# A graph-attention block on one core: the centring of the weights cut into three pieces, loads and value products reordered, deeper rings

## The chip, the cores and the metric

The kernel runs on one core of a Trainium2 chip. The metric is the device time of one execution in microseconds; lower is better. All inputs start in the chip's main memory, and the result is written there.

## The reference

64 graphs of 128 nodes with 256 features each go through two layers. All graphs share one 128 x 128 adjacency matrix.

```python
def layernorm(x):                       # over the last axis, eps 1e-5
    return (x - mean(x)) / sqrt(var(x) + 1e-5)

qkv  = (x @ w_qkv) -> q, k, v           # 8 heads of 32
attn = softmax(where(adj == 0, -inf, q @ k.T / sqrt(32)))
o    = (attn @ v) @ w_proj + b_proj
o    = o + (layernorm(o) * ln_gamma + ln_beta)
x1   = layernorm(x + o)
y    = adj @ x1
out  = layernorm(x1 + (y @ weight + bias))
```

The kernel uses that a LayerNorm removes the mean: it subtracts the row mean of `w_proj`, of `weight` and of both biases once (the centring), so that `o` and `u = x1 + y @ weight + bias` come out with mean zero where that is needed, and the factor on `o` becomes `1 + rstd * gamma`.

## The kernel before

The kernel is written for five engines by hand, each with its own instruction order and with semaphores between them. One batch is one graph. The batches go through a pipeline six iterations deep: in iteration `t` the kernel makes q or k for a coming pair of batches, scores of batch `t`, exponentials of `t` and `t-1`, transposed probabilities and attention of `t-2`, projection and first LayerNorm of `t-3`, the aggregation over the graph and the second product of `t-4`, and the last LayerNorm of `t-5`. A matrix product in good precision is three products of high and low parts (`fp32r`), so each operand is split: ScalarE copies the high part, VectorE subtracts to get the low part.

Each engine works through its queue in the order in which the code issues it. A wait written in that order (`wait_ge`) holds everything of that engine that is issued after it.

- **TensorE**, iteration `t`: second half of q or k (L461), `project` of `t-3` (L471), transposes of banks 2 and 3 of `t-2` (L482), scores of `t` (L491; the tiles of bank `j` wait for the exponentials of bank `j` of batch `t-1`), transposes of banks 0 and 1 (L500), aggregation of `t-4` (L509), value product of `t+1` (L521), first half of the next q or k (L533), attention of `t-2` (L544), the second layer's product of `t-4` (L557). Products of high and low parts are all recorded at L448.
- **ScalarE**, iteration `t`: exponentials of banks 0, 2, 1 of `t-1` (L241), the copy of q or k (L258), at `t == 1` the high parts of the centred `w_proj` and `w_gnn` (L232), copies of the transposed probabilities (L267, L278) around the output's scaling (L274), `y_t_hi` (L282), the gamma factor `gain` (L290), the copy of the values of `t+1` (L294), exponentials of bank 3 of `t`, `o_t_hi` (L299).
- **VectorE**, iteration `t`: at `t == 1` first `center_weights` (L370); then the statistics of t and u (L373 to L381) and of o (L384, L392), the inverses of the row sums (L389, L397), `x1` (L400), the masks of banks 3, 0, 1 (L356), at `t == 2` the low parts of `w_proj` and `w_gnn` (L408, L410), `y_t_lo`, the scaling of o (L417), the mask of bank 2, `t_sb` (L424), `o_t_lo`, `u_sb` (L432), and a wait for its own `t_sb` and `u_sb` (L434, L436).
- **GpSimd**: splits x for q and k (L193, L197), takes the reciprocal roots (L206, L210), normalises the probabilities (L182), adds biases (L219, L227).
- **SyncE**: all loads and stores (L138 to L168), in one queue.

`center(n, dest, rows)` (L322) is three dependent VectorE instructions: statistics, aggregate, subtract. `center_weights` (L330) does it for the two halves of `w_proj`, for `b_proj` (with four more instructions that split it in two), for `b_gnn` and for the two halves of `w_gnn`.

Of the kernel before, what the change touches and what calls it, by code (L numbers as in the profile page):

```python
# [4 lines left out]
F32 = mybir.dt.float32  # L5
# [5 lines left out]
def gnn_block_kernel(nc, x, x_t, adj, adj_cols, w_qkv, w_proj, b_proj, gamma, beta, w_gnn, b_gnn, out):  # L11

    B, N, D = x.shape
# [8 lines left out]
    HUGE = 3e38  # L24

    ctx = ExitStack()
    with ctx:
# [28 lines left out]
        x_in = sb("x_in", [128, 3, 2, D])  # L56
        xt_in = sb("xt_in", [128, 3, KC, 2, N])
        xt_hi = sb("xt_hi", [128, 3, KC, 2, N], F32R)
        xt_lo = sb("xt_lo", [128, 3, KC, 2, N], F32R)
        q_t, k_t = sb("q_t", [128, 2, KC, 2, N]), sb("k_t", [128, 2, KC, 2, N])  # L60
        v_sb = sb("v_sb", [128, 6, D])
        xb = sb("xb", [128, 4, D])

        probs = sb("probs", [128, 2, HC, KC, N])
        neg_max, row_sum, row_inv = (sb(n, [128, 2, HC, KC]) for n in ("neg_max", "row_sum", "row_inv"))
        probs_t = sb("probs_t", [128, 2, HC, KC, N])
        o_t_hi, o_t_lo = sb("o_t_hi", [128, 2, KC, N], F32R), sb("o_t_lo", [128, 2, KC, N], F32R)
        gain = sb("gain", [128, 2, D])
        t_sb = sb("t_sb", [128, 2, D])
        x1, x1_bias = sb("x1", [128, 2, D]), sb("x1_bias", [128, 2, D])  # L70
        y_t_hi, y_t_lo = sb("y_t_hi", [128, 2, KC, N], F32R), sb("y_t_lo", [128, 2, KC, N], F32R)
        u_sb = sb("u_sb", [128, 3, D])
        out_sb = sb("out_sb", [128, 4, D])

        o_raw, t_raw, u_raw = (sb(n, [128, 2, 9]) for n in ("o_raw", "t_raw", "u_raw"))
        o_mv, o_rstd = sb("o_mv", [128, 2, 2]), sb("o_rstd", [128, 2, 1])

        tu_mv, tu_rstd = sb("tu_mv", [128, 3, 2, 2]), sb("tu_rstd", [128, 3, 2, 1])
# [4 lines left out]
        xt_loaded, x_loaded = ([sem(f"{n}{i}") for i in range(3)] for n in ("xt_loaded", "x_loaded"))  # L83
        out_stored = [sem(f"out_stored{n}") for n in range(4)]
# [18 lines left out]
        o_stats, o_moments, o_rstd_made, gain_made = sem("o_stats"), sem("o_moments"), sem("o_rstd_made"), sem("gain_made")  # L103
# [11 lines left out]

        def kq_real(t):
            return 0 <= pair_of(t) < PAIRS
# [5 lines left out]
        FIRST, LAST = -6, B + 6  # L123
# [3 lines left out]
        def _(sp):  # L127
            def load_xt(p):
                sp.dma_start(xt_in[:, p % 3], x_t[p]).then_inc(xt_loaded[p % 3], 16)

            def load_x(p):
                sp.dma_start(x_in[:, p % 3], x[2 * p:2 * p + 2].rearrange("b n d -> n b d")).then_inc(x_loaded[p % 3], 16)
# [23 lines left out]

            for t in range(FIRST, LAST):
                if t % 2 == 1 and 3 <= (t + 9) // 2 < PAIRS:
                    sp.wait_ge(xt_lo_made, (t + 9) // 2 - 2)
                    load_xt((t + 9) // 2)  # L160
                if t % 2 == 1 and 3 <= (t + 3) // 2 < PAIRS:
                    sp.wait_ge(x_added, 2 * ((t + 3) // 2 - 2))
                    load_x((t + 3) // 2)
                if real(t - 6):
                    sp.wait_ge(out_made, t - 5)
                    sp.dma_start(out[t - 6], out_sb[:, (t - 6) % 4]).then_inc(out_stored[(t - 6) % 4], 16)
            for n in range(4):
                sp.wait_ge(out_stored[n], 16 * (B // 4))  # L168

        @block.gpsimd  # L170
        def _(pool):
# [7 lines left out]
            def normalise(i, b):  # L179
                p = probs[:, b % 2, 2 * i:2 * i + 2]  # L180
                pool.wait_ge(inv_made[i], b + 1)
                nc.gpsimd.tensor_tensor(  # L182
                    p, p, row_inv[:, b % 2, 2 * i:2 * i + 2, :, None].to_broadcast([128, 2, KC, N]),
                    ALU.mult).then_inc(normed[i], 1)

            for t in range(FIRST, LAST):

                if t % 2 == 1 and 0 <= (t + 5) // 2 < PAIRS:
                    p = (t + 5) // 2
                    pool.wait_ge(xt_loaded[p % 3], 16 * (p // 3 + 1))  # L190
                    if p >= 3:
                        pool.wait_ge(v_done, 2 * p - 4)
                    nc.gpsimd.tensor_copy(xt_hi[:, p % 3], xt_in[:, p % 3]).then_inc(xt_hi_made, 1)  # L193
                if t % 2 == 0 and 0 <= (t + 4) // 2 < PAIRS:
                    p = (t + 4) // 2
                    pool.wait_ge(xt_hi_made, p + 1)
                    nc.gpsimd.tensor_tensor(xt_lo[:, p % 3], xt_in[:, p % 3], xt_hi[:, p % 3].bitcast(F32),  # L197
                                            ALU.subtract).then_inc(xt_lo_made, 1)
                if 0 <= t - 4 <= B:
                    if t - 4 == 0:  # L200
                        pool.wait_ge(pool_set, 1)
                    if real(t - 4):
                        pool.wait_ge(t_moments, t - 3)
                    if real(t - 5):
                        pool.wait_ge(u_moments, t - 4)
                    nc.gpsimd.tensor_tensor(tu_rstd[:, (t - 4) % 3, :, 0], tu_mv[:, (t - 4) % 3, :, 1], minus_half[:],  # L206
                                            ALU.pow).then_inc(tu_rstd_made, 1)
                if real(t - 3):
                    pool.wait_ge(o_moments, t - 2)
                    nc.gpsimd.tensor_tensor(o_rstd[:, (t - 3) % 2], o_mv[:, (t - 3) % 2, 1:2], minus_half[:, 0:1],  # L210
                                            ALU.pow).then_inc(o_rstd_made, 1)
                if real(t - 1):
                    normalise(1, t - 1)
                    normalise(0, t - 1)
                if real(t - 4):
                    if t == 4:
                        pool.wait_ge(centered, 4)
                    pool.wait_ge(x1_made, t - 3)
                    nc.gpsimd.tensor_tensor(x1_bias[:, t % 2], x1[:, t % 2], b_gnn_c[:], ALU.add).then_inc(x1_biased, 1)  # L219
                if real(t - 1):  # L220
                    b = t - 1
                    if b == 0:
                        pool.wait_ge(beta_in, 16)
                    pool.wait_ge(x_loaded[b // 2 % 3], 16 * (b // 6 + 1))
                    if b >= 4:
                        pool.wait_ge(t_made, b - 3)
                    nc.gpsimd.tensor_tensor(xb[:, b % 4], x_in[:, b // 2 % 3, b % 2], beta_b[:], ALU.add).then_inc(x_added, 1)  # L227

        @block.scalar
        def _(act):  # L230
# [7 lines left out]
            def exps(j, b):  # L238
                act.wait_ge(masked[j], b + 1)
                for c in range(KC):  # L240
                    last = nc.scalar.activation(  # L241
                        probs[:, b % 2, j, c], s_bank[j][:, c * N:c * N + N], ACT.Exp,
                        bias=neg_max[:, b % 2, j, c:c + 1], scale=-1.0, accum_out=row_sum[:, b % 2, j, c:c + 1])
                last.then_inc(exp_done[j], 1)

            weights_high_part(1, wk_in)
            weights_high_part(0, wq_in)
            weights_high_part(2, wv_in)

            for t in range(FIRST, LAST):  # L250
                if real(t - 1):
                    exps(0, t - 1)
                    exps(2, t - 1)
                    exps(1, t - 1)
                if kq_real(t):
                    act.wait_ge(kq_done, kq_count(t))
                    dest = (k_t, q_t)[t % 2]
                    nc.scalar.activation(dest[:, pair_of(t) % 2], kq_bank[:].rearrange("p (c b n) -> p c b n", c=KC, b=2),  # L258
                                         ACT.Copy).then_inc(kq_made, 1)
                if t == 1:  # L260
                    act.wait_ge(centered, 2)
                    high_part(wproj_hi[:], wproj_c[:])
                    act.wait_ge(centered, 6)
                    high_part(wgnn_hi[:], wgnn_c[:])
                if real(t - 2):
                    act.wait_ge(pt_done[1], t - 1)
                    nc.scalar.activation(probs_t[:, t % 2, 2:4], v_bank[:].rearrange("p (j c n) -> p j c n", j=2, c=KC),  # L267
                                         ACT.Copy).then_inc(pt_made[1], 1)
                if real(t - 5):
                    b = t - 5  # L270
                    act.wait_ge(tu_rstd_made, b + 2)
                    if b >= 4:
                        act.wait_ge(out_stored[b % 4], 16 * (b // 4))
# [309 lines left out]
```

## Time and profile before

| | |
|---|---|
| Median of 3 runs | 465.31 us (465.20 to 465.61) |
| The profiled execution: its own time, its span | 465.82 us, 464.0 us |
| TensorE busy | 440.7 us, 95% of the span |
| ScalarE busy | 402.0 us, 87% |
| VectorE busy | 394.3 us, 85% |
| GpSimd busy | 356.9 us, 77% |
| Mean granted TensorE clock | 0.965 of 2.4 GHz |

All durations below come from the one profiled execution; its span runs from the first to the last instruction. The granted clock (PEclk) is 1.00 at 2.4 GHz and 0.50 at 1.2 GHz. Busy time of an engine counts its instructions, not its waits.

### The profile page before, as it was taken

Reading aid. Unit: us, or ns where it says so; the run is one execution under the profiler, and the core shown is the slowest. Engines: PE = TensorE matmul, PEld = TensorE weight load, DVE = VectorE, ACT = ScalarE, POOL = GpSimd, SP = SyncE. Lnnn points to the kernel's source line nnn. Section 1 sums busy time; section 2 is a strip of 40 time slices with the busy share of each in tenths; the row PEclk is TensorE's granted clock in tenths of the full one; section 3 lists DMA queues with packets and bytes.
Section 4 is the critical chain, followed back from the end, with each engine's and each line's share of the span. In section 5 each row is a group of like instructions: output and inputs, shape, how many; then the busy total and the mean of one; then the engine's idle time right before and its main releaser. Section 6 shows DMA issues by size and latency. Waiting matters only on the chain.

```text
span 464.0 us, 14945 instructions
## 1 busy us (share of the span) xinstructions
PE 440.7 (95%) x4824; PEld 395.2 (85%) x4824; DVE 394.3 (85%) x1957; ACT 402.0 (87%) x1542; POOL 356.9 (77%) x457
## 2 busy tenths in 40 slices
PE   7789999999999999999999999999999999999762
PEld 7678889989898989899989999898989898997651
DVE  2858989898899989998989898989999899989752
ACT  4478999999999999999999999999999999999631
POOL 4268878888888888888898888888888888767731
PEclk9859999999999999999999999999999999999975
DMA  7310121222212221221212212222122111100000
GB/s 252 112 48 23 59 72 51 66 71 66 60 41 67 69 70 49 70 70 58 57 50 70 69 52 67 69 65 62 40 69 69 47 47 47 49 14 24 23 25 23
DMA packets 24689, 27.97 MB, mean 60 GB/s; under 512 B 2210, under 2 KB 20516, under 8 KB 24612
## 3 DMA queue, kind: packets, MB, share of 16 engines
q1 hardware_dynamic: 24612, 27.01, 19.2%
q8 instruction: 40, 0.66, 0.6%
q14 instruction: 37, 0.30, 0.2%
HBM read 18.61 MB, written 8.39 MB: 58 GB/s over the span
## 4 chain that ended last, share of the span: by engine, by line
PE 87%; DVE 6%; issue 2%; ACT 2%; POOL 1%; DMA 1%; SPq 0%; POOLq 0%; DVEq 0%
PE v_bank L448 22%; PE kq_bank L448 19%; PE w_bank L448 9%; PE s_bank L491 9%; PE oy_bank L544 8%; PE kq_bank L500 8%; PE oy_bank L509 6%; PE v_bank L482 6%; PE w_bank L471 2%; DVE s_bank L356 1%; DMA wqkv<-in_L_gnn_w_qkv 1%; POOL tu_rstd L206 1%; ACT probs L241 1%; DVE u_sb L432 1%; DVE t_raw L373 1%
## 5 line engine op out<-in xcount | busy, mean ns | idle before, releaser
L241 ACT ACTIVATE probs<-s_bank,neg_max 128x128 f32<-128x128 f32 x512 | 181.1, 379 | 0.0
L356 DVE CUSTOM_DVE_ANT_0 s_bank<-s_bank,block_add 128x128 f32<-128x128 f32 x512 | 132.4, 320 | 5.8 <-PE s_bank L491 5.8
L182 POOL TENSOR_TENSOR probs<-probs,row_inv 128x512 f32<-128x512 f32 x128 | 130.5, 1041 | 7.2 <-DVE row_inv L397 7.1
L241 ACT ACTIVATION_READ_ACCUMULATOR probs<-s_bank,neg_max 128x1 f32 x512 | 112.8, 220 | 0.0
L206 POOL TENSOR_TENSOR tu_rstd<-tu_mv,minus_half 128x2 f32<-128x2 f32 x65 | 45.7, 703 | 83.7 <-DVE tu_mv L381 83.4
L356 DVE DVE_READ_ACCUMULATOR2_ANT neg_max<- 128x1 f32 x512 | 71.4, 139 | 0.0
L448 PE MATMUL kq_bank<-xt_hi,wqkv_hi 128*128 128x256 f32 x256 | 52.3, 286 | 0.9 <-DVE wqkv_lo L315 0.8
L448 PE MATMUL kq_bank<-xt_lo,wqkv_hi 128*128 128x256 f32 x256 | 52.2, 286 | 0.0
L278 ACT ACTIVATE probs_t<-kq_bank 128x512 f32<-128x512 f32 x64 | 38.3, 598 | 15.9 <-PE kq_bank L500 15.6
L448 PE MATMUL kq_bank<-xt_hi,wqkv_lo 128*128 128x256 f32 x256 | 51.7, 284 | 0.0
L491 PE MATMUL s_bank<-k_t,q_t 32*128 32x128 f32 x1024 | 49.3, 299 | 1.5 <-ACT probs L241 1.5
L227 POOL TENSOR_TENSOR xb<-x_in,beta_b 128x256 f32<-128x256 f32 x64 | 47.9, 748 | 0.0
L491 PEld LDWEIGHTS s_bank<-k_t,q_t 32*128 32x128 f32 x1024 | 36.4, 187 | 13.0 <-issue 10.5
L219 POOL TENSOR_TENSOR x_bias<-x,b_gnn_c 128x256 f32<-128x256 f32 x64 | 47.0, 735 | 0.5 <-DVE x L400 0.5
L509 PE MATMUL oy_bank<-adj_t,x 128*128 128x128 f32 x256 | 40.9, 283 | 5.6 <-DVE x L400 5.5
L544 PE MATMUL oy_bank<-probs_t,v_sb 128*32 128x128 f32 x1024 | 41.7, 281 | 4.3 <-DVE y_t_lo L315 4.3
L315 DVE TENSOR_TENSOR o_t_lo<-oy_bank,o_t_hi 128x256 fp32r<-128x256 f32 x64 | 27.1, 424 | 19.4 <-ACT o_t_hi L299 19.1
L274 ACT ACTIVATE out_sb<-u_sb,tu_rstd 128x256 f32<-128x256 f32 x64 | 32.4, 506 | 12.0 <-POOL tu_rstd L206 11.9
L500 PE MATMUL kq_bank<-ident,probs 128*128 128x128 f32 x256 | 42.5, 289 | 0.0
L482 PE MATMUL v_bank<-ident,probs 128*128 128x128 f32 x256 | 39.4, 277 | 2.6 <-POOL probs L182 2.6
L197 POOL TENSOR_TENSOR xt_lo<-xt_in,xt_hi 128x512 fp32r<-128x512 f32 x32 | 41.5, 1298 | 0.2
L448 PEld LDWEIGHTS kq_bank<-xt_hi,wqkv_hi 128*128 128x128 f32 x256 | 39.8, 191 | 2.0 <-issue 1.1
(88 smaller groups left out, 1197.2 us busy)
## 6 DMA issues: line engine op xcount, KB each, us to landing
xt_in<-in_x_cols SPq DMA_DIRECT2D x32, 256.0 KB, 2.7
x_in<-in_x SPq DMA_DIRECT2D x32, 256.0 KB, 2.9
result<-out_sb SPq DMA_DIRECT2D x64, 128.0 KB, 1.9
wqkv<-in_L_gnn_w_qkv SPq DMA_DIRECT2D x3, 256.0 KB, 4.3
wproj<-in_L_gnn_w_proj SPq DMA_DIRECT2D x1, 256.0 KB, 5.6
wgnn<-in_L_gnn_weight SPq DMA_DIRECT2D x1, 256.0 KB, 5.6
beta_b<-in_L_gnn_ln_beta SPq DMA_DIRECT2D x1, 128.0 KB, 5.4
gamma_b<-in_L_gnn_ln_gamma SPq DMA_DIRECT2D x1, 128.0 KB, 4.9
```

The lines of the kernel that those rows point to most:

```text
L182: nc.gpsimd.tensor_tensor(p, p, row_inv[:, b % 2, 2 * i:2 * i + 2, :, None].to_broadcast([128, 2, KC, N]), ALU.mult).then_inc(normed[i], 1)
L206: nc.gpsimd.tensor_tensor(tu_rstd[:, (t - 4) % 3, :, 0], tu_mv[:, (t - 4) % 3, :, 1], minus_half[:], ALU.pow).then_inc(tu_rstd_made, 1)
L219: nc.gpsimd.tensor_tensor(x1_bias[:, t % 2], x1[:, t % 2], b_gnn_c[:], ALU.add).then_inc(x1_biased, 1)
L227: nc.gpsimd.tensor_tensor(xb[:, b % 4], x_in[:, b // 2 % 3, b % 2], beta_b[:], ALU.add).then_inc(x_added, 1)
L241: last = nc.scalar.activation(probs[:, b % 2, j, c], s_bank[j][:, c * N:c * N + N], ACT.Exp, bias=neg_max[:, b % 2, j, c:c + 1], scale=-1. ...
L356: last = nc.vector.tensor_tensor_reduce(out=s, in0=s, in1=block_add[:], scale=-SCALE, scalar=HUGE, op0=ALU.add, op1=ALU.min, accum_out=neg ...
L448: last = nc.tensor.matmul(dest, parts_l[i](c), parts_r[j](c), start=start and n == 0, stop=n == len(terms) - 1)
L482: last = nc.tensor.transpose(v_bank[:, i * N:i * N + N], probs[:, b % 2, 2 + i // 2, i % 2], ident[:])
L491: last = nc.tensor.matmul(s_bank[j][:, c * N:c * N + N], q_t[32 * j:32 * j + 32, p, c, b], k_t[32 * j:32 * j + 32, p, c, b], start=True, s ...
L500: last = nc.tensor.transpose(kq_bank[:, i * N:i * N + N], probs[:, b % 2, i // 2, i % 2], ident[:])
L509: last = nc.tensor.matmul(oy_bank[:, c * N:c * N + N], x1[:, b % 2, 128 * c:128 * c + 128], adj_t[:], start=True, stop=True)
L544: last = nc.tensor.matmul(oy_bank[32 * j:32 * j + 32, c * N:c * N + N], v_sb[:, b % 6, first:first + 32], probs_t[:, b % 2, j, c], start=T ...
```

## The change

The three parts of `center_weights` become functions of their own and go behind the masks of batches 0, 1 and 2. ScalarE's two high parts move to the heads of iterations 1 and 3, each behind a wait for its piece. The value weights are split in iteration 0 and not ahead of the loop, and the value product of batch 0 comes after the scores of batch 0. Rings of 2, 3, 4 or 6 buffers become 3, 4 or 8. The gamma factor is computed with `Copy` and a constant bias of 1.0 in place of `Identity` with a bias read from a tile. Some waits change place: the statistics of t and u each wait for their own input, and a store is issued one iteration later in SyncE's queue. The rest of the diff moves code into functions.

```diff
+    LATE = 1
+    XR, PR, VR, BR, SR, OR = 4, 3, 8, 8, 4, 4
...
+        def values_in(t):
+            return [] if t < 0 else [b for b in (range(2) if t == 0 else (t + 1,)) if real(b)]
...
# SyncE
             load_xt(1)
-            load_x(0)
-            sp.dma_start(beta_b[:], beta.partition_broadcast(128)).then_inc(beta_in, 16)
             sp.dma_start(wproj[:], w_proj.rearrange("(c p) e -> p c e", p=128)).then_inc(wproj_in, 16)
             sp.wait_ge(bias_zero, 1)
             sp.dma_start(bias_rows[0:2, :], b_proj.partition_broadcast(2)).then_inc(bias_in, 16)
+            load_x(0)
+            sp.dma_start(beta_b[:], beta.partition_broadcast(128)).then_inc(beta_in, 16)
             sp.dma_start(gamma_b[:], gamma.partition_broadcast(128)).then_inc(gamma_in, 16)
             load_xt(2)
-            load_x(1)
...
             sp.dma_start(adj_t[:], adj_cols).then_inc(adjt_in, 16)
+            load_x(1)
+            load_xt(3)
             load_x(2)
+            load_x(3)
...
# ScalarE
+            def o_factor(b):
+                if b == 0:
+                    act.wait_ge(gamma_in, 16)
+                act.wait_ge(o_rstd_made, b + 1)
+                nc.scalar.activation(o_mult[:, b % PR], gamma_b[:], ACT.Copy, bias=1.0, scale=o_rstd[:, b % SR]).then_inc(o_mult_made, 1)
...
             weights_high_part(1, wk_in)
             weights_high_part(0, wq_in)
-            weights_high_part(2, wv_in)
             for t in range(FIRST, LAST):
+                if t == 0:
+                    weights_high_part(2, wv_in)
                 if t == 1:
                     act.wait_ge(centered, 2)
                     high_part(wproj_hi[:], wproj_c[:])
+                if t == 3:
                     act.wait_ge(centered, 6)
                     high_part(wgnn_hi[:], wgnn_c[:])
+                if real(t - 1):
+                    exps(0, t - 1)
...
# VectorE
+            def t_statistics(b):
+                dve.wait_ge(t_made, b + 1)
+                nc.vector.bn_stats(t_raw[:, b % SR, 0:6], t_sb[:, b % SR]).then_inc(t_stats, 1)
...
+            def u_statistics(b):
+                dve.wait_ge(u_made, b + 1)
+                nc.vector.bn_stats(u_raw[:, b % SR, 0:6], u_sb[:, b % SR]).then_inc(u_stats, 1)
...
-                if t == 1:
-                    center_weights()
+                if t == 0:
+                    weights_low_part(3, 2)
...
                 if real(t - 2):
+                    o_low_part(t - 2)
+                if real(t - 4):
+                    add_x1(t - 4)
+                if t == 0:
+                    center_w_proj()
+                if t == 1:
+                    dve.wait_ge(hi_made, 4)
+                    low_part(wproj_lo[:], wproj_c[:], wproj_hi[:], lo_made)
+                    center_biases()
+                if t == 2:
+                    center_w_gnn()
+                if t == 3:
+                    dve.wait_ge(hi_made, 5)
+                    low_part(wgnn_lo[:], wgnn_c[:], wgnn_hi[:], lo_made)
-                if real(t - 3):
-                    dve.wait_ge(t_made, t - 2)
-                if real(t - 4):
-                    dve.wait_ge(u_made, t - 3)
...
# TensorE
             def k_or_q(t, m):
-                p = pair_of(t) % 3
+                p = pair_of(t)
+                if t < 0:
+                    pe.wait_ge(lo_made, t + 3)
+                pe.wait_ge(xt_lo_made, p + 1)
...
+                for b in values_in(t):
+                    if t == 0:
+                        if b > 0:
+                            pe.wait_ge(v_made, b)
...
+                    values_of(b)
```

## Rows read from the trace of the kernel before

**Rows 1.** Stages: us, busy us (instructions) by engine, PEclk, DMA share, GB/s

```profile
15.00:20.00 5.00, 4.06 (x34) 3.43 (x33) 4.65 (x18) 3.31 (x16) 0.61 (x1) 0.89 0.10 36
20.00:25.00 5.00, 2.42 (x11) 1.90 (x10) 4.69 (x27) 2.23 (x11) 2.04 (x3) 0.50 0.01 2
...
30.00:35.00 5.00, 5.00 (x44) 4.02 (x44) 2.03 (x8) 3.66 (x19) 1.04 (x2) 0.74 0.24 56
200.00:300.00 100.00, 100.00 (x1138) 90.51 (x1137) 90.79 (x462) 93.90 (x364) 83.69 (x108) 1.00 0.21 62
```

**Rows 2.** Chain of waits in order of time, steady batches: start, us, what

```profile
379.86 0.57 PE oy_bank L544 x16
...
386.43 0.57 PE oy_bank L544 x16
```

**Rows 3.** Chain of waits, batches 2 and 3: scores and attention of each

```profile
26.51 1.23 PE s_bank L491 x12
...
31.34 1.01 PE oy_bank L544 x16
...
34.91 0.76 PE s_bank L491 x14
...
37.98 0.62 PE oy_bank L544 x16
```

**Rows 4.** Timeline around 14 us: start, us, engine, line, operation

```profile
13.36 0.30 DVE L356 CUSTOM_DVE_ANT_0 s_bank<-s_bank,block_add 128x128 f32<-128x128 f32 x1 [4.97 <-PE s_bank L491]
...
14.41 0.36 ACT L241 ACTIVATE probs<-s_bank,neg_max 128x128 f32<-128x128 f32 x1
...
15.31 0.42 DVE L324 BATCH_NORM_STATS2 center_raw<-wproj 128x6 f32<-128x256 f32 x1
```

**Rows 5.** Timeline from 16 to 24 us

```profile
17.19 0.42 DVE L324 BATCH_NORM_STATS2 center_raw<-bias_rows 128x6 f32<-128x256 f32 x1
...
17.36 0.71 PE L491 MATMUL s_bank<-k_t,q_t 32*128 32x128 f32 x12 [0.91 <-ACT probs L241]
17.62 0.69 ACT L232 ACTIVATE wproj_hi<-wproj_c 128x512 fp32r<-128x512 f32 x1
...
19.83 0.42 DVE L324 BATCH_NORM_STATS2 center_raw<-b_gnn_b 128x6 f32<-128x256 f32 x1
...
22.38 0.35 DVE L328 TENSOR_SCALAR wgnn_c<-wgnn,center_mv 128x256 f32<-128x256 f32 x1
...
22.77 0.63 ACT L232 ACTIVATE wgnn_hi<-wgnn_c 128x512 fp32r<-128x512 f32 x1 [4.46 <-DVE wgnn_c L328]
...
23.57 0.36 ACT L241 ACTIVATE probs<-s_bank,neg_max 128x128 f32<-128x128 f32 x1
```

**Rows 6.** Timeline from 28 to 33 us

```profile
28.84 0.69 DVE L315 TENSOR_TENSOR wproj_lo<-wproj_c,wproj_hi 128x512 fp32r<-128x512 f32 x1
...
32.70 0.36 ACT L241 ACTIVATE probs<-s_bank,neg_max 128x128 f32<-128x128 f32 x1
...
32.84 0.42 DVE L315 TENSOR_TENSOR o_t_lo<-oy_bank,o_t_hi 128x256 fp32r<-128x256 f32 x1 [1.66 <-ACT o_t_hi L299]
```

**Rows 7.** Stages near the end of the kernel, columns as in rows 1

```profile
438.50:441.50 3.00, 3.00 (x16) 2.97 (x17) 2.14 (x8) 0.34 (x1) 1.10 (x3) 0.55 0.03 8
442.50:445.10 2.60, 1.36 (x23) 1.00 (x21) 1.12 (x3) 1.84 (x5) 0.76 (x2) 1.00 0.14 50
```

**Rows 8.** Chain of waits at the end, one batch of it

```profile
414.20 0.43 DVE u_sb L432
...
414.73 0.43 DVE t_raw L373
...
420.50 0.44 DVE u_sb L432
```

**Rows 9.** ScalarE's groups by line: shapes xcount | busy us, mean ns | idle

```profile
L290 ACT ACTIVATE gain<-gamma_b,ones_f,o_rstd 128x256 f32<-128x256 f32 x64 | 38.4, 601 | 0.0
...
L274 ACT ACTIVATE out_sb<-u_sb,tu_rstd 128x256 f32<-128x256 f32 x64 | 32.4, 506 | 12.0 <-POOL tu_rstd L206 11.9
```

More of the change, by code:

```diff
@@ L66, in gnn_block_kernel @@
[L66 to L75, printed above, removed]
@@ L80, in gnn_block_kernel @@
+        u_sb = sb("u_sb", [128, SR, D])
+        out_sb = sb("out_sb", [128, OR, D])
+        o_raw, t_raw, u_raw = (sb(n, [128, SR, 9]) for n in ("o_raw", "t_raw", "u_raw"))
+        o_mv, o_rstd = sb("o_mv", [128, SR, 2]), sb("o_rstd", [128, SR, 1])
+        tu_mv, tu_rstd = sb("tu_mv", [128, 8, 2, 2]), sb("tu_rstd", [128, 8, 2, 1])
         s_bank = [bank(f"s_bank{j}") for j in range(HC)]
         kq_bank, v_bank, oy_bank, w_bank = bank("kq_bank"), bank("v_bank"), bank("oy_bank"), bank("w_bank")
-        xt_loaded, x_loaded = ([sem(f"{n}{i}") for i in range(3)] for n in ("xt_loaded", "x_loaded"))
@@ L267, in _ @@
-                    nc.scalar.activation(probs_t[:, t % 2, 2:4], v_bank[:].rearrange("p (j c n) -> p j c n", j=2, c=KC),
-                                         ACT.Copy).then_inc(pt_made[1], 1)
+                    evict_probs(1, v_bank, t - 2)
                 if real(t - 5):
[L270 to L273, printed above, removed]
-                    nc.scalar.activation(out_sb[:, b % 4], u_sb[:, b % 3], ACT.Copy,
-                                         scale=tu_rstd[:, (b + 1) % 3, 1]).then_inc(out_made, 1)
+                    normalise_u(t - 5)
@@ L328, in center, with center_w_proj @@
                 nc.vector.tensor_scalar(dest, rows, center_mv[:, n, 0:1], None, ALU.subtract).then_inc(centered, 1)
-            def center_weights():
+            def center_w_proj():
                 dve.wait_ge(wproj_in, 16)
@@ new lines, in scores_of @@
+            def scores_of(b):
+                p = b // 2
+                pe.wait_ge(kq_made, kq_count(2 * p - 1))
+                for c in range(KC):
+                    for j in (3, 0, 1, 2):
+                        if c == 0 and b >= 1:
+                            pe.wait_ge(exp_done[j], b)
+                        last = nc.tensor.matmul(s_bank[j][:, c * N:c * N + N], q_t[32 * j:32 * j + 32, p % PR, c, b % 2],
+                                                k_t[32 * j:32 * j + 32, p % PR, c, b % 2], start=True, stop=True)
+                        if c == KC - 1:
+                            last.then_inc(s_done[j], 1)
@@ new lines, in transpose_probs, with attend @@
+            def transpose_probs(i, to_bank, b):
+                pe.wait_ge(normed[i], b + 1)
+                for n in range(4):
+                    last = nc.tensor.transpose(to_bank[:, n * N:n * N + N], probs[:, b % PR, 2 * i + n // 2, n % 2], ident[:])
+                last.then_inc(pt_done[i], 1)
+            def attend(b):
+                pe.wait_ge(pt_made[0], b + 1)
+                pe.wait_ge(pt_made[1], b + 1)
+                pe.wait_ge(v_made, b + 1)
+                for c in range(KC):
+                    for j in range(HC):
+                        first = 32 * (HC * c + j)
+                        last = nc.tensor.matmul(oy_bank[32 * j:32 * j + 32, c * N:c * N + N], v_sb[:, b % VR, first:first + 32],
+                                                probs_t[:, b % PR, j, c], start=True, stop=True)
+                last.then_inc(pv_done, 1)
@@ new lines, in project @@
+            def project(b):
+                if b == 0:
+                    pe.wait_ge(lo_made, 4)
+                    pe.wait_ge(ones_made, 1)
+                    pe.wait_ge(bias_made, 1)
+                pe.wait_ge(ot_lo_made, b + 1)
+                nc.tensor.matmul(w_bank[:, 0:D], ones_r[:], bias_parts[:], start=True, stop=False)
+                product(w_bank[:, 0:D], [lambda c, o=o: o[:, b % PR, c] for o in (o_t_hi, o_t_lo)],
+                        [lambda c, w=w: w[:, c] for w in (wproj_hi, wproj_lo)], start=False).then_inc(proj_done, 1)
@@ new lines, in aggregate, with transform @@
+            def aggregate(b):
+                if b == 0:
+                    pe.wait_ge(adjt_in, 16)
+                pe.wait_ge(x1_made, b + 1)
+                for c in range(KC):
+                    last = nc.tensor.matmul(oy_bank[:, c * N:c * N + N], x1[:, b % SR, 128 * c:128 * c + 128], adj_t[:],
+                                            start=True, stop=True)
+                last.then_inc(y_done, 1)
+            def transform(b):
+                if b == 0:
+                    pe.wait_ge(lo_made, 5)
+                pe.wait_ge(yt_lo_made, b + 1)
+                product(v_bank[:, 0:D], [lambda c, y=y: y[:, b % PR, c] for y in (y_t_hi, y_t_lo)],
+                        [lambda c, w=w: w[:, c] for w in (wgnn_hi, wgnn_lo)]).then_inc(w_done, 1)
@@ L486, in _ @@
-                    p, b = t // 2 % 2, t % 2
-                    for c in range(KC):
-                        for j in (3, 0, 1, 2):
-                            if c == 0 and t >= 1:
-                                pe.wait_ge(exp_done[j], t)
-                            last = nc.tensor.matmul(s_bank[j][:, c * N:c * N + N], q_t[32 * j:32 * j + 32, p, c, b],
-                                                    k_t[32 * j:32 * j + 32, p, c, b], start=True, stop=True)
-                            if c == KC - 1:
-                                last.then_inc(s_done[j], 1)
```

431 lines of the change are left out of this document (220 added, 211 removed).

## The prediction

> **What bounds the kernel now.** I read the page first, then the busy times and the clock by stage, then the timeline and the chain of waits of the first 40 us, and last the chain at the end.
>
> From 200 to 300 us TensorE is busy for the whole 100 us at the full clock, with VectorE at 91% and ScalarE at 94% [rows 1]. In such a stretch the chain is TensorE alone: one batch takes 386.43 - 379.86 = 6.57 us [rows 2]. The change adds nothing to TensorE's work there, so the time can move only in the start, in the end, or if the 6.57 us are not TensorE's own.
>
> The start has a hole. From 20 to 25 us TensorE worked 2.42 of 5 us and its granted clock was 0.50, the 1.2 GHz level [rows 1]. The clock fell at about 18.9 (0.89 over 15 to 20: 1.1 us at half), after TensorE had been partly idle from 15.5 to 17.4 us, and rose at about 32.6 (0.74 over 30 to 35: 2.6 us at half), after work without a pause since 26.51 [rows 1, 3]. VectorE is the cause of the hole: it centres all weights and biases in one block from 15.31 to 22.73 us [rows 4, 5], and the inverses and masks of batches 0 and 1 stand behind that block. ScalarE waits 4.46 us for its end [rows 5].
>
> **The change, part by part.** I follow which queue is held by which piece. Names: the scores of batch b "resume" when the exponentials of all four banks of batch b-1 are done; A is the end of the attention product of batch 0.
>
> *Piece 1, w_proj, behind the masks of batch 0.* VectorE starts `center_w_proj` at 15.31, where it started `center_weights` before; it takes 17.19 - 15.31 = 1.88 us and its result stands at about 17.27 [rows 4, 5]. But ScalarE now waits for it at the head of iteration 1, ahead of the exponentials of banks 0, 2 and 1 of batch 0. Before, those ran without a stop from 14.41 and the high part of w_proj came after them, at 17.62 [rows 4, 5]. Now: high part at 17.30, exponentials from 17.30 + 0.58 = 17.88 (its 0.69 us less about 0.1 of overlap with the next). Eight of them from 14.41 let the scores of batch 1 resume at 17.36, 2.95 us later [rows 4, 5]; six take a quarter less of the 2.75 that is theirs (each bank's pair 0.69), 2.26 us, so the scores resume at 20.14 in place of 17.36, 2.8 us late. What else moves here is covered by this wait: the value product and copy of batch 0, the high and low parts of w_v (the exponentials of bank 3 may start up to 1.7 us later than 14.41 and still be done before 17.3), and the reordered loads, since VectorE found w_proj landed at 15.31 without a wait.
>
> *From there to batch 2.* TensorE is now idle, but for a few tiles, for 3 us, longer than the idle time after which it fell to half. I take half clock from 20.1. Scores 1.23 us at half, a value product of six about as long, the copy: ScalarE starts the exponentials of bank 3 of batch 1 near 23.1, against 23.57 before [rows 3, 5]. So of the 7.4 us that VectorE's block took, only 0.5 us is won there. The scores of batch 2 resume 2.95 later, near 26.1 (before, 26.51). By then TensorE has worked without a pause for 6 us, as before 32.6, and I take full clock from here. The same stretch, resumed scores to the end of attention, took 38.60 - 35.0 = 3.6 us at full clock and 32.35 - 26.51 = 5.84 us at half [rows 3] (35.0 is worked out under piece 3). A is then 26.1 + 3.6 = 29.7; before it was 32.35. That is the gain of the split, 2.65 us.
>
> *Piece 2, the biases, behind the masks of batch 1.* Masks from 21.0 to 23.0 (eight took 15.31 - 13.36 = 1.95), the low part of w_proj 0.6 of its 0.69, the rest overlapped, the biases 19.83 - 17.19 = 2.64 [rows 4, 5, 6]: done at 26.2. The exponentials that VectorE needs next end near 26.1, so I cost it at 0.1; each further 1 us of lateness would cost up to 1 us.
>
> *Piece 3, w_gnn, behind the masks of batch 2.* This one stands behind the low part of O of batch 0, which needs A. The low part starts 32.84 - 32.35 = 0.49 after A and takes 0.42, then come 22.73 - 19.83 = 2.90 us of centring, 0.04 to ScalarE [rows 5, 6]: 29.7 + 3.8 = 33.5. ScalarE waits for exactly this at the head of iteration 3, ahead of the exponentials of banks 0, 2 and 1 of batch 2, with nothing to do since 30.1: a wait of 3.4 us takes the place of the 4.46. High part, 0.63 less 0.1 of overlap: exponentials from 34.0, before 32.70 [rows 6]. Scores of batch 3 resume at 36.3, before at 32.70 + 2.26 = 35.0. **Stage term: 1.3 us lost.**
>
> ScalarE's row of 4.46 us idle ahead of the w_gnn high part shows that nothing behind a waiting instruction ran [rows 5]. The Trainium skill, "TensorE: Matmul & The Clock Gate", section "Architectural detail: the array is 16× 32×32, not 1× 128×128", says that ScalarE and VectorE are strict first-in first-out; that rule speaks against this change. If the exponentials could pass the wait they would start at 30.1, the scores of batch 3 would resume at 32.4, and the result would be 2.6 us faster at this place in place of 1.3 slower.
>
> *TensorE's clock again.* TensorE ends its work of batch 0 and 1 near 32.0 and has almost nothing until 36.3, twice the idle time after which the clock fell. So batch 3 begins at 1.2 GHz; before, it ran at full clock. Whole stretch at half: 5.84 - 3.6 = 2.2 us more, and a little beyond it. At the end of the kernel the clock was 0.55 over 438.5 to 441.5 and 1.00 from 442.5 [rows 7], so it can come back within 4 us of work; then 1.4 us. **Clock term: 1.8 us lost** (0 to 2.6).
>
> *Low part of w_gnn* (0.6 us of VectorE, behind the low part of O of batch 1) lies beside TensorE's project, transposes and scores: nothing; at most 0.6.
>
> *Steady batches.* One more wait of TensorE (x_t's low part, long made) per batch: nothing. VectorE no longer waits for u before the statistics of t: in the chain t_raw starts at 414.73 where u_sb ended at 414.63, a gap of 0.10 [rows 8], and it could overlap u_sb's tail by about as much again. The gamma factor (0.60 us) gets a constant bias; with one operand less, the nearest row is out_sb's, 0.51 us [rows 9]. Both are off the path while TensorE sets 6.57 us. Deeper rings: TensorE waited for no buffer, nothing. Stores one iteration later in the queue's order wait for the same event: nothing.
>
> *The end.* In the last batches the chain goes through VectorE and GpSimd, 420.50 - 414.20 = 6.30 us each, with u_sb to t_raw in it [rows 8]. Four to six such links by 0.10 to 0.18: **0.6 us won** (0.4 to 1.1).
>
> **Sum.** 1.3 + 1.8 - 0.6 = 2.5 us slower. The profiled execution had a span of 464.0 and a time of 465.82, 0.51 above the median 465.31. So 468.3 against 465.82, and 467.8 against the median. I count a difference under 0.2% (0.93 us) as none.
>
> **Rivals.**
> - *The batch period shrinks (the other side).* If part of the 6.57 us is VectorE's loop (u, statistics, tu_rstd, x1, masks, y low part, attention), then its saving of 0.10 to 0.18 us counts some 57 times. It needs (2.5 + 0.93)/57 = 0.06 us per batch to decide for faster. With 0.09 each: -5.1 + 2.5 = 462.7. Against it: TensorE busy 100.00 of 100 [rows 1], and the same loop closes in 6.30 once TensorE has less to do [rows 8], so it has 0.27 to spare.
> - *The clock stays at full through the first gap.* Scores of batch 2 resume about 1.2 earlier, A is 28.5, stage term 0; with the second clock term 1.8 or 0: 1.2 or -0.6, so 464.7 to 466.5. For it: the idle time is broken by two tiles; against it, the fall at 18.9 after less.
> - *The clock does not come back by 26.* A = 26.1 + 5.84, near 32: 2.2 more, 470.0.
> - *It does nothing:* the split hides what it should, piece 3's wait is as short as what it replaces, and the moved stall is all there is: 465.3.
>
> **Chances.** The forecast, with either length of the slow stretch, 0.60, 466.4 to 469.0. First gap at full clock 0.12; clock back late 0.09; nothing 0.09; shorter period 0.10. Half of the second rival ends within 0.2%. Faster 0.15, same 0.20, slower 0.65. Range 464.4 to 470.0, which leaves out most of the shorter-period case and the far end of the late clock.
>
> **What would show it.** Right: ScalarE's w_gnn high part waits about 3.4 us for VectorE and starts near 33.5; w_proj's starts at 17.3 with exponentials of banks 0, 2, 1 behind it; scores of batch 1 resume near 20.1 and of batch 3 near 36.3; a second dip of the clock between 34 and 42 us; from 50 to 400 us the period 6.57 unchanged. Wrong: ScalarE's second wait under 1.5 us, one dip only, or another period. A batch period that differs by 0.06 us would overturn everything above.

## The result

The changed kernel takes 466.63 us (median of 20 runs, 464.48 to 468.04), the kernel before 465.47 us (20 runs, 464.85 to 466.22). The ratio is 1.0026, 95% interval 1.0016 to 1.0036: 1.2 us slower. The interval excludes no change at all, but its lower end, 0.16%, lies under the 0.2% that the prediction counts as none. The forecast was 2.5 us slower, 467.8, range 464.4 to 470.0. The direction held and the size was twice too large. The term for the wait for u was too small, and the two main terms turned out not to be independent of each other.

Twenty runs of the kernel before lie within 1.4 us, those of the changed kernel within 3.6 us. That spread is part of the result and comes up again under e10.

### The profile page after: what moved, and what is told of

It reads as the page before. It is cut to its first block, busy times and chain, and to the rows that moved or that the text cites. A ratio compares the mean times of both kernels' runs of the same rounds, so it can differ in the third digit from the quotient of the medians.

```text
span 464.8 us, 14883 instructions
## 1 busy us (share of the span) xinstructions
PE 439.7 (95%) x4824; PEld 394.8 (85%) x4824; DVE 392.5 (84%) x1957; ACT 395.9 (85%) x1542; POOL 358.2 (77%) x457
## 4 chain that ended last, share of the span: by engine, by line
PE 89%; DVE 5%; ACT 2%; issue 2%; POOL 1%; POOLq 0%
PE v_bank L539 22%; PE kq_bank L539 19%; PE w_bank L539 9%; PE s_bank L567 9%; PE oy_bank L585 8%; PE kq_bank L575 8%; PE oy_bank L604 6%; PE v_bank L575 6%; PE w_bank L595 2%; DVE s_bank L410 1%; PE w_bank L533 1%; ACT probs L272 1%; POOL tu_rstd L221 1%; DVE x L455 1%; DVE y_t_lo L365 0%
## 5 line engine op out<-in xcount | busy, mean ns | idle before, releaser
L272 ACT ACTIVATION_READ_ACCUMULATOR probs<-s_bank,neg_max 128x1 f32 x512 | 110.8, 216 | 0.0
L228 POOL TENSOR_TENSOR o_rstd<-o_mv,minus_half 128x1 f32<-128x1 f32 x64 | 35.4, 553 | 13.7 <-DVE o_mv L434 6.7
```

The lines of the kernel that those rows point to most:

```text
L272: last = nc.scalar.activation(probs[:, b % PR, j, c], s_bank[j][:, c * N:c * N + N], ACT.Exp, bias=neg_max[:, b % SR, j, c:c + 1], scale=- ...
```

## The profile after

The profiled execution has a span of 464.8 us and a time of 466.57 us. The stages, with the columns of [rows 1]:

```profile
15.00:20.00 5.00, 2.94 (x25) 2.42 (x23) 2.01 (x10) 3.96 (x19) 0.69 (x1) 0.91 0.60 216
20.00:25.00 5.00, 5.00 (x30) 4.78 (x31) 4.36 (x23) 2.59 (x14) 4.41 (x4) 0.50 0.01 2
25.00:30.00 5.00, 5.00 (x58) 4.05 (x57) 3.69 (x22) 3.92 (x15) 3.22 (x4) 0.91 0.00 2
30.00:35.00 5.00, 2.68 (x20) 2.14 (x18) 3.38 (x11) 1.69 (x9) 0.07 (x1) 1.00 0.32 105
35.00:40.00 5.00, 4.09 (x29) 3.67 (x28) 2.50 (x19) 3.35 (x13) 3.44 (x5) 0.66 0.02 3
200.00:300.00 100.00, 100.00 (x1148) 90.53 (x1150) 90.26 (x459) 92.81 (x368) 83.78 (x107) 1.00 0.21 61
```

The hole of 20 to 25 us in [rows 1] is filled: TensorE works all 5 us, though at 1.2 GHz. In its place there are two holes, 15 to 20 (2.94 us busy against 4.06) and 30 to 35 (2.68 against 5.00), and a second dip of the granted clock, 0.66 over 35 to 40.

The timeline where the pieces stand (start, us, engine, line, operation, idle before and its end), against [rows 4 to 6]:

```profile
15.12 0.42 DVE L374 BATCH_NORM_STATS2 center_raw<-wproj 128x6 f32<-128x256 f32 x1
...
17.12 0.63 ACT L263 ACTIVATE wproj_hi<-wproj_c 128x512 fp32r<-128x512 f32 x1 [0.50 <-DVE wproj_c L378]
...
17.65 0.35 ACT L272 ACTIVATE probs<-s_bank,neg_max 128x128 f32<-128x128 f32 x1
...
19.89 1.23 PE L567 MATMUL s_bank<-k_t,q_t 32*128 32x128 f32 x12 [0.91 <-ACT probs L272]
```

```profile
29.64 0.39 ACT L294 ACTIVATE o_t_hi<-oy_bank 128x256 fp32r<-128x256 f32 x1 [0.47 <-PE oy_bank L585]
...
30.39 0.42 DVE L374 BATCH_NORM_STATS2 center_raw<-b_gnn_b 128x6 f32<-128x256 f32 x1
...
33.33 0.63 ACT L263 ACTIVATE wgnn_hi<-wgnn_c 128x512 fp32r<-128x512 f32 x1 [3.31 <-DVE wgnn_c L378]
...
33.87 0.35 ACT L272 ACTIVATE probs<-s_bank,neg_max 128x128 f32<-128x128 f32 x1
```

ScalarE copies O of batch 0 at 29.64 and then does nothing for 3.31 us, although the masks of batch 2 are long there: the exponentials stand behind the wait for `wgnn_c`. They start at 33.87 where they started at 32.70 before [rows 6].

The chain of waits over batches 2 and 3 (start, us, what), against [rows 3]:

```profile
26.09 0.66 PE s_bank L567 x16
...
28.99 0.62 PE oy_bank L585 x16
...
36.10 1.20 PE s_bank L567 x12
...
40.38 0.62 PE oy_bank L585 x16
```

Attention of batch 0 ends at 29.61, 2.74 us earlier than before (32.35). Attention of batch 1 ends at 41.00, 2.40 us later than before: the lead is lost and as much again. 36.10 to 41.00 is 4.9 us for what took 3.6 us at full clock.

At the end, u to the statistics of t (chain of waits), against [rows 8]. From the start of `u_sb` to the end of `t_raw` it is 0.75 us and was 0.96:

```profile
422.17 0.42 DVE u_sb L461
422.59 0.33 DVE t_raw L447
...
428.52 0.42 DVE u_sb L461
428.94 0.34 DVE t_raw L447
```

In the middle the batches take 6.56 or 6.57 us, as before. But the kernel before has four longer ones among them, of 6.87, 6.60, 6.62 and 6.81 us, 0.62 us in all, and the changed kernel has none. The start of TensorE's project of the same batch lies 2.4 us later than before at 48 us and 1.77 us later at 415 us. This is one of the long ones, in the timeline of the kernel before, and under it the same three instructions one batch earlier:

```profile
60.28 0.20 DVE L381 BATCH_NORM_AGGREGATE tu_mv<-u_raw 128x2 f32<-128x9 f32 x1
...
60.98 0.71 POOL L206 TENSOR_TENSOR tu_rstd<-tu_mv,minus_half 128x2 f32<-128x2 f32 x1 [1.77 <-DVE tu_mv L381]
...
61.72 0.41 DVE L400 TENSOR_SCALAR x<-t_sb,tu_mv,tu_rstd 128x256 f32<-128x256 f32 x1 [0.49 <-POOL tu_rstd L206]
```

```profile
53.71 0.20 DVE L381 BATCH_NORM_AGGREGATE tu_mv<-u_raw 128x2 f32<-128x9 f32 x1
...
54.05 0.71 POOL L206 TENSOR_TENSOR tu_rstd<-tu_mv,minus_half 128x2 f32<-128x2 f32 x1 [0.70 <-DVE tu_mv L381]
...
54.80 0.41 DVE L400 TENSOR_SCALAR x<-t_sb,tu_mv,tu_rstd 128x256 f32<-128x256 f32 x1
```

GpSimd starts its root 0.50 us after `tu_mv` in place of 0.14; VectorE idles for 0.49 us ahead of x1, x1 starts 0.35 us late (6.92 us after the one before it), and the next project, behind the aggregation that reads x1, is 0.30 us late. Why GpSimd starts late there is not known. With u's statistics 0.2 us earlier the loop has that much more room.

## The experiments

All were timed in five rounds beside the kernel before; ratios are to that kernel, and 0.001 is 0.47 us. The changed kernel's ratio for comparison: 1.0026.

**e1: ScalarE's second wait moved.**

```diff
-                if t == 3:                       # ahead of exps(0), exps(2), exps(1)
-                    act.wait_ge(centered, 6)
-                    high_part(wgnn_hi[:], wgnn_c[:])
...
                 if kq_real(t):
                     evict_k_or_q(t)
+                if t == 3:
+                    act.wait_ge(centered, 6)
+                    high_part(wgnn_hi[:], wgnn_c[:])
```

> The changed kernel, with ScalarE's high part of w_gnn (and its wait) moved behind the exponentials of banks 0, 2, 1 of batch 2 and the copy of q. Theory (the wait at the head of iteration 3 is the loss, and the second dip of the clock follows from it): the exponentials start near 29.9 in place of 33.87, the attention of batch 1 ends near 36.7 in place of 41.0, no second dip; 4.3 us faster than the changed kernel, 462.3, about 3 us faster than the kernel before. Rival (VectorE's centring of w_gnn itself is the bound, since the masks of batch 3 stand behind it): at most 1 us faster than the changed kernel, 465.6 or more.

Measured: 462.56 us, ratio 0.9934 (0.9921 to 0.9948), 4.3 us faster than the changed kernel, by the ratios (4.1 by the medians), as the theory had it. ScalarE's timeline:

```profile
28.52 0.39 ACT L294 ACTIVATE o_t_hi<-oy_bank 128x256 fp32r<-128x256 f32 x1 [0.34 <-PE oy_bank L585]
28.80 0.36 ACT L272 ACTIVATE probs<-s_bank,neg_max 128x128 f32<-128x128 f32 x1
...
32.27 0.63 ACT L263 ACTIVATE wgnn_hi<-wgnn_c 128x512 fp32r<-128x512 f32 x1 [0.77 <-DVE wgnn_c L378]
```

The exponentials now fill the time of the centring, and the wait that is left is 0.77 us. VectorE's centring is as long as in the changed kernel (2.95 us against 2.92) and at the same place in its queue, so the rival (VectorE's centring holds the gain to 1 us) falls, though the chain of waits of e1 still runs through the centring. The granted clock over 30 to 35 and 35 to 40 us was 1.00. In this execution it was also 1.00 through the first hole, where the changed kernel's profiled execution dipped at the same instructions; 1.1 us of the gain in this trace come from there (attention of batch 0 ends at 28.50).

**e2: both waits moved.** As e1, and `act.wait_ge(centered, 2)` with the high part of `w_proj` behind `evict_k_or_q(1)` too.

> As e1, and also the high part of w_proj behind the exponentials of banks 0, 2, 1 of batch 0. Theory (the first wait costs its 1.15 us, 16.50 to 17.65, and the first dip follows from the hole): 1.2 to 2.6 us faster than e1, 459.7 to 461.1. Rival (the value product and the biases' piece set the pace of batch 1 anyway): same as e1 within 0.5 us.

Measured: 460.19 us, ratio 0.9877 (0.9858 to 0.9895), 2.4 us faster than e1 and 5.5 us faster than the kernel before. The first wait was worth about as much as the upper end of the theory.

**e4: one block again, everything else as changed.**

```diff
                 if t == 1:
+                    center_w_proj()
+                    center_biases()
+                    center_w_gnn()
```

The low parts stand in iteration 2 and both high parts behind the copy of q in iteration 1, as before.

> The changed kernel with the centring in one block at the head of iteration 1 and both high parts behind the copy of q, as before; all else as changed. Theory (the split costs 2.4 us in the start, the missing wait for u wins 1.0 at the end and 0.6 in the middle): 463.9, 1.6 us faster than before. Rival (reordered loads, values and rings carry part of the loss of the start): 465 or more.

Measured: 462.93 us, ratio 0.9942 (0.9928 to 0.9955). So the split with its two waits costs 0.0084 of the time, 3.9 us (3.1 to 4.7); all other parts of the change together win 2.7 us. Its first batches stand where they stood before (chain of waits: scores of batch 2, attention of batch 0, project of batch 1, which began at 39.51 before, scores of batch 4):

```profile
26.35 1.23 PE s_bank L564 x12
...
31.18 1.01 PE oy_bank L582 x16
...
39.38 0.36 PE w_bank L592
...
40.88 0.75 PE s_bank L564 x13
```

In the two profiled executions the changed kernel is 2.6 us behind e4 at the project of batch 1 and 2.7 us at the last project (446.65 against 443.92), but 4.3 us in the span. The other 1.6 us come behind the last project, where the clock fell for good 0.9 us ahead of that project in the changed kernel and about 5 us behind it in e4 (stages of the changed kernel, then of e4):

```profile
445.00:448.00 3.00, 3.00 (x29) 2.80 (x25) 2.18 (x7) 0.38 (x1) 0.00 (x0) 0.63 0.02 5
```

```profile
445.00:448.00 3.00, 0.68 (x4) 0.52 (x4) 1.35 (x5) 1.21 (x3) 1.95 (x3) 1.00 0.12 44
```

**e5: the kernel before without the wait for u.**

```diff
                 if real(t - 4):
+                    dve.wait_ge(t_made, t - 3)
                     nc.vector.bn_stats(t_raw[:, t % 2, 0:6], t_sb[:, t % 2]).then_inc(t_stats, 1)
                 if real(t - 5):
+                    dve.wait_ge(u_made, t - 4)
                     nc.vector.bn_stats(u_raw[:, (t - 5) % 2, 0:6], u_sb[:, (t - 5) % 3]).then_inc(u_stats, 1)
...
-                if real(t - 3):
-                    dve.wait_ge(t_made, t - 2)
-                if real(t - 4):
-                    dve.wait_ge(u_made, t - 3)
```

> The kernel before, where only the wait for u ahead of the statistics of t is gone (each statistics instruction waits for its own input). Theory: no long batch in the middle (0.6 us) and 0.5 to 1.0 at the end, so 463.9 to 464.4. Rival (the end is won by the shorter gamma factor, the middle is chance): within 0.3 us of before.

Measured: 463.02 us, ratio 0.9946 (0.9933 to 0.9959), 2.5 us faster than before; the theory had 1.1 to 1.6. Two of the long batches are still there in its profiled execution, shorter (6.67 for 6.87, 6.62 for 6.81), where the theory had none. It is the same as e4 within 0.2 us, with intervals of 0.6 us to either side, though e4 has the new loads, value order, rings and gamma factor as well. Those together are worth nothing that shows here.

**e7 and e8: the same wait gone only at the end, or only up to there.** In e5, the old wait is kept for `t < 61` (e7) or for `t >= 61` (e8).

> The kernel before, the wait for u gone only from iteration 61 on, where TensorE makes no more q and k. Theory (the loop through VectorE and GpSimd closes later than TensorE's work only there): about 2.0 of the 2.6 us, 463.6. Rival (TensorE's long batches in the middle are most of it): 0.6 us or less, 465.0.

> The kernel before, the wait for u gone only up to iteration 60. Theory: 0.5 us, the few long batches, 465.1. Rival: about 2 us, 463.6.

Measured: e7 463.67 us, ratio 0.9962 (0.9949 to 0.9975), 1.8 us faster than before; e8 464.33 us, ratio 0.9972 (0.9962 to 0.9983), 1.3 us faster. The end is the larger part, as the theory had it; e8 by its timings wins more than twice the 0.5 us that I gave it. The profiled execution of e8 shows 0.5 us less in the middle (its long batches are 6.67 and 6.61 in place of 6.87 and 6.81) and 0.7 us less after 414 us, where its instructions are those of the kernel before. All of that lies behind the last project: 17.0 us to the end of the span, where the kernel before takes 17.95. In e8 the clock fell for good about 5 us behind the start of the last project, in the kernel before about 3. Whether the missing wait has a part in that is open. In e7 the starts of project are 6.10, 6.12 and 5.98 us apart where they were 6.29, 6.32 and 6.26, so a link of the chain is 0.19 to 0.28 us shorter, once per batch. It also has no dip of the clock where the kernel before has one (stages of e7, against [rows 7]; the last row is e5's):

```profile
438.50:441.50 3.00, 2.26 (x18) 1.94 (x17) 2.33 (x9) 1.28 (x3) 1.64 (x4) 1.00 0.01 3
442.50:445.10 2.60, 2.03 (x26) 1.66 (x27) 2.15 (x6) 0.79 (x2) 0.00 (x0) 1.00 0.06 17
```

```profile
437.00:440.00 3.00, 3.00 (x15) 3.00 (x16) 1.74 (x6) 0.38 (x1) 0.82 (x2) 0.51 0.00 0
```

e5, which lacks the wait too, does have that dip in its own execution, so it is not shown that the missing wait is what keeps the clock up.

**e3: the wait for u put back into the changed kernel.** One line, `dve.wait_ge(u_made, t - 4)`, ahead of `t_statistics`.

> The changed kernel with the old wait put back: VectorE waits for u before the statistics of t. If the missing wait is worth as much in the changed kernel as in the kernel before (there its removal gave 2.6 us), this one needs 469.2. If the gamma factor and the rings carry part of it, 467.5 to 468.5. If the 2.6 us were chance, 466.6.

Measured: 467.80 us, ratio 1.0041 (1.0028 to 1.0054), 0.7 us above the changed kernel by the ratios and 1.2 by the medians. The interval of that difference, about 0 to 1.5 us, leaves out the 2.5 us of e5, and only just reaches nothing. The wait costs less in the changed kernel. The long batches are back (6.66 and 6.69) but fewer, the last batches are 0.11 to 0.15 us longer each (6.44, 6.16 and 6.10 against 6.31, 6.05 and 5.95 between starts of project), and the clock was at 1.00 from 434 to 447 us in its profiled execution, with the wait in place.

**e6: the gamma factor as before, in the changed kernel.**

```diff
-                nc.scalar.activation(o_mult[:, b % PR], gamma_b[:], ACT.Copy, bias=1.0, scale=o_rstd[:, b % SR])
+                nc.scalar.activation(o_mult[:, b % PR], gamma_b[:], ACT.Identity, bias=ones_f[:, 0:1], scale=o_rstd[:, b % SR])
```

> The changed kernel with the gamma factor as before, Identity with its bias read from a tile. Theory (0.50 in place of 0.60 us, off the path while TensorE sets the pace): 0 to 0.3 us slower than the changed kernel, 466.6 to 466.9. Rival (it is the reason why putting back the wait for u cost 1.2 us and not 2.6): 1 us slower or more.

Measured: 466.52 us, ratio 1.0019 (1.0007 to 1.0031): the same as the changed kernel. The instruction is 0.509 us with the constant (601 ns before, [rows 9]):

```profile
L306 ACT ACTIVATE o_mult<-gamma_b,o_rstd 128x256 f32<-128x256 f32 x64 | 32.6, 509 | 0.0
```

It is off the path in the changed kernel, so the gamma factor does not explain e3.

**e10: the holes filled with idle work.**

```diff
+                for n in range({1: 14, 3: 20}.get(t, 0)):
+                    nc.tensor.transpose((w_bank if t == 1 else oy_bank)[:, 0:128], ident[:], ident[:])
                 if real(t):
                     scores_of(t)
```

> The changed kernel, with idle work for TensorE in its two holes: 14 transposes of the identity ahead of the scores of batch 1, 20 ahead of those of batch 3, into banks that nobody uses then. Nothing else moves. Theory (the clock costs 1.3 us after the second hole and up to 1.2 after the first): no dip in either, the attention of batch 1 ends near 38.6 in place of 41.0, 464.1 to 465.3. Rival (the clock's part of the loss is nothing, all of it is the wait): 466.6, the same as the changed kernel.

Measured: 464.53 us, ratio 0.9977 (0.9964 to 0.9990), 0.0049 below the changed kernel, 2.3 us. Nothing but TensorE's idle work differs, so about 2 us of the changed kernel's time is the clock. Which dips were saved is not shown. The expectation that no dip would be left failed in the profiled execution: it stayed at 1.00 to 35 us and was 0.66 over 35 to 40, although 20 transposes had filled 2.35 us of the second hole:

```profile
20.00:25.00 5.00, 3.98 (x38) 3.50 (x38) 4.40 (x22) 3.78 (x21) 4.34 (x4) 1.00 0.01 3
...
35.00:40.00 5.00, 4.73 (x44) 4.16 (x45) 3.13 (x21) 3.27 (x11) 4.27 (x5) 0.66 0.00 0
```

But that execution took 465.82 us, the slowest of the twelve. Sorted by the mean granted clock of each execution, the twelve are:

```
mean clock 0.976 to 0.977   465.68  465.82  464.89  465.45
mean clock 0.980 to 0.982   464.69  465.32  464.36  464.36
mean clock 0.986 to 0.988   463.43  463.74  463.53  463.38
```

The same code takes 2 us less where the clock stays up. The changed kernel's own 20 runs go the same way more loosely, from 464.48 (0.981) to 468.04 (0.969), with 466.54 at the lowest clock (0.968): a kernel with holes leaves it to the single execution how many of them cost a dip.

**e9, e11 and e12: further versions.** e9 and e11 start from e2.

```diff
# VectorE
                 if t == 2:
-                    center_w_gnn()               # b_gnn and both halves, behind o_low_part(0)
+                    center_w_gnn(3)              # b_gnn, ahead of o_low_part(0)
...
+                    center_w_gnn(4)              # first half, behind it
+                if t == 3:
+                    center_w_gnn(5)              # second half, ahead of o_low_part(1)
# ScalarE: the high part of w_gnn ahead of o_high_part(1)
# VectorE, t == 4: its low part behind y_low_part(0)
```

> The changed kernel with both high parts behind ScalarE's exponentials, and w_gnn's piece cut again: b_gnn ahead of the low part of O of batch 0, the first half of w_gnn behind it, the second half in iteration 3 ahead of the low part of O of batch 1, the low part of w_gnn in iteration 4 behind y's low part of batch 0. In e2 the whole w_gnn piece still held the copies of the probabilities until 32.5, and its low part, 1.40 us long beside GpSimd, held the first LayerNorm of batch 0: the two batches took 7.19 and 7.42 us. Theory (VectorE has room in iterations 3 and 4): 1 to 1.5 us faster than e2, 458.7 to 459.2. Rival (VectorE has no room, each piece holds another chain): same as e2, 460.2, or slower.

Measured: 463.11 us, ratio 0.9943 (0.9925 to 0.9961), 3 us slower than e2; the theory fell. The chain of waits of e9 shows which chain the second half holds:

```profile
34.89 0.96 DVE wgnn_c L378
...
35.88 0.63 ACT wgnn_hi L263
36.51 0.28 ACT o_t_hi L294
36.81 0.43 DVE o_t_lo L365
...
37.38 0.55 PE w_bank L600
```

ScalarE's copy of O of batch 1 now waits behind the high part of w_gnn. It is the same fault as in the change: a wait for a piece, put ahead of work that others need.

> As e9, with 12 transposes of the identity ahead of the scores of batch 1. Theory (a clock that falls in the hole of batch 1 costs 0.5 to 1 us where it falls): 0.5 us faster than e9. Rival: the same, or slower where the transposes hold the scores up.

Measured: 461.59 us, ratio 0.9920 (0.9903 to 0.9937), 1.5 us by the medians and 1.1 by the ratios below e9, where 0.5 was expected; by the intervals the difference isn't clear of nothing.

e12 is e2 with the low part of w_gnn in iteration 4, behind `t_aggregate(0)`.

> As e2 (both high parts behind the exponentials), with the low part of w_gnn moved from the end of iteration 3 to behind the first statistics of t in iteration 4, so that it lies beside GpSimd's root instead of ahead of it. Theory (its 1.4 us are on the chain of waits in e2): 0.7 to 1.4 us faster than e2, 458.8 to 459.5. Rival (VectorE's queue is full there, as e9 showed elsewhere): 460.2 or more.

Measured: 459.89 us, ratio 0.9885 (0.9867 to 0.9903). In the profiled execution the step does what was expected: the batch that took 7.42 us between starts of project in e2 takes 6.74. The timings do not confirm a gain over e2 (ratio 0.9877). e2 and e12 are the fastest versions, 5.4 to 5.8 us (1.2%) faster than the kernel before and 6.4 to 6.9 us faster than the changed one, by medians and by ratios.

## Why the prediction came out as it did

**Piece 1: held.** Forecast: high part of w_proj at 17.30, exponentials from 17.88, scores of batch 1 resumed at 20.14. Measured: 17.12, 17.65, 19.89. The clock fell in the hole. e2 shows that the wait was avoidable, worth about 2.4 us.

**From there to batch 2: held in this execution.** A was forecast for 29.7 and came at 29.61, the clock at full again from 25 to 26 us. e1's profiled execution shows the second rival's clock instead, 1.00 all through, with A at 28.50 where the rival had 28.5.

**Piece 2: held.** The biases ended at 26.5 against 26.2, and the masks of batch 2 started at once behind them.

**Piece 3: held.** Forecast 3.4 us of waiting, to 33.5; measured 3.31, to 33.33. The stage term was 1.3 and measured 36.10 - 35.0 = 1.1. The forecast that nothing behind the wait could run was the decisive one; when e1 takes the exponentials out from behind it, 4.3 us come back. In the two traces attention of batch 1 ends at 35.74 in place of 41.00, and 1.1 of these 5.3 us stem from the clock in the first hole.

ScalarE's 3.31 us of idle time had ready exponentials right behind it, and none of them ran. The Trainium skill states that ScalarE is strict first-in first-out ("TensorE: Matmul & The Clock Gate", "Architectural detail: the array is 16× 32×32, not 1× 128×128"), and this trace agrees.

**The clock term, 1.8: near enough.** 4.9 - 3.6 = 1.3 in the profiled execution. About 2 us over many runs by e10, which fills both holes and doesn't tell them apart.

**The start as a whole: about the right size, but not the whole cost.** Forecast 1.3 + 1.8 = 3.1; the trace shows 2.5 at the project of batch 1 and 2.4 later. e4 against the changed kernel gives 3.9, but in their traces 1.6 of it lies behind the last project, where the clock fell for good earlier. The prediction had no term for that. The same holds across the traces of kernels without the wait for u: from the last project to the end it is 16.4 to 16.6 us in e4, e5, e9 and e12, where the clock fell for good 5 us or more behind the start of that project, and 18.1 or 18.2 us in e2 and the changed kernel, where it fell 0.9 us ahead of it. What decides when it falls there is open.

**The wait for u: mis-sized, the step that failed.** The term was 0.6 us won, for the end alone, with the sentence that the missing wait and the shorter gamma factor "are off the path while TensorE sets 6.57 us". Without that wait the kernel before is 2.5 us faster (e5): 1.8 with it gone only at the end (e7), 1.3 with it gone only up to iteration 60 (e8), of which e8's trace shows 0.5 in the middle. I sized the links at 0.10 to 0.18 us; from the start of u_sb to that of t_raw it went from 0.53 to 0.34, so a link was about right. What the term left out is the middle and what the clock does at the end. I took 100.00 us busy of 100 as proof that TensorE waits for nobody in the middle, where TensorE's busy time hides a late x1: four batches in 60 were longer.

**The first rival (the period shrinks) was partly true.** It had a threshold of 0.06 us per batch; 0.62 us in all of the trace, or 1.3 us by e8 over some 57 batches, is 0.01 to 0.02 per batch, so it didn't turn the sign.

**Rings, loads, values, gamma factor: nothing that shows, held** (e4 against e5, e6).

**The terms do not add.** Take the wait away first and then split: -2.5 (e5) and +3.9 (e4 to the changed kernel), 1.4 together, against 1.2 measured. Split first, with the wait kept (e3), and then take it away: +1.9 and -0.7, 1.2 together by the ratios. Either way the sum has to close, since each order is a chain of neighbouring kernels, so the closing proves nothing about the terms. The forecast's +3.1 lies between the two sizes of the split; its -0.6 is below both sizes of the wait. The small net result is two effects of opposite sign, and how large each is depends on whether the other is there.

**Open.** Why the wait for u costs 2.5 us in the kernel before and only 0.7 to 1.2 in the changed one (e3). In the profiled executions the links at the end are 0.19 to 0.28 us longer with the wait in the one and 0.11 to 0.15 in the other, and the clock at the end differs from trace to trace; no run holds that clock fixed.

## What to carry to other kernels

When a serial block is cut up and put behind other work, look not at where the pieces stand but at where their consumers wait: a wait placed in an in-order queue ahead of ready work gives the saved time back, and moving it a few instructions down was worth 6.4 us by the medians here (e2 against the changed kernel). Ask of an engine's wait for its own earlier result whether anything needs it; one such line cost 2.5 us of 465 in the kernel before, and about 1 us in the changed one. Where an engine is shown 100% busy, still compare the batch times one by one, and where a clock can dip in a hole, compare many runs and each run's mean clock, not one trace.

## What the runs showed of the hardware

VectorE's subtraction of two 128 x 512 operands took 0.69 us for w_proj in [rows 6], but in e2 the same shape took 1.47 us while GpSimd ran its own subtraction (timeline of e2):

```profile
35.76 1.28 POOL L210 TENSOR_TENSOR xt_lo<-xt_in,xt_hi 128x512 fp32r<-128x512 f32 x1
...
36.12 1.47 DVE L365 TENSOR_TENSOR wgnn_lo<-wgnn_c,wgnn_hi 128x512 fp32r<-128x512 f32 x1
```

GpSimd's instruction took 1.28 us there, about its median of 1.29 us in the changed kernel's trace, so VectorE alone paid. It isn't always so. In the changed kernel VectorE's low part of w_proj took 0.86 us and a 0.35 us subtraction of the biases' centring 0.70 us, and the GpSimd instruction beside both took 1.72 us (that of the biases began at 24.16):

```profile
22.71 0.86 DVE L365 TENSOR_TENSOR wproj_lo<-wproj_c,wproj_hi 128x512 fp32r<-128x512 f32 x1
...
22.98 1.72 POOL L210 TENSOR_TENSOR xt_lo<-xt_in,xt_hi 128x512 fp32r<-128x512 f32 x1
```

In e9 a 0.35 us subtraction of the centring took 0.95 us beside GpSimd's `xt_lo`.

The granted clock at the same instructions differed from execution to execution: it dipped in the first hole of the changed kernel's profiled execution and not in e1's, whose code is the same up to there.
